# A DLRM tower on one core: the late layers of block 2 behind the last products, the last output in column halves

## The chip, the cores and the metric

The kernel runs on one NeuronCore of a Trainium2 chip. The metric is the device time of one execution in microseconds (us). Three runs of the kernel before took 188.28, 189.24 and 189.46 us, median 189.24. A further execution, the one that the hardware profiler took apart, took 188.94 us.

## What is computed

There are 512 samples. Each has 26 rows of 64 numbers, taken from 26 tables by its ids, and 256 dense numbers. The reference, cut to what matters:

```python
x = layer_norm(dense_t @ Wd.T, gd, bd)                       # 512 x 128
y = layer_norm(einsum('bnd,ed->bne', sparse_t, Ws), gs, bs)  # 26 rows of 128 each
y = layer_norm(einsum('bne,pn->bep', y, Wsi), gsi, bsi)      # over 32 channels
T = concatenate([x[:, None, :], swapaxes(y, 1, 2)], axis=1)  # 33 rows a sample
Z = einsum('bnd,bmd->bnm', T, T)                             # 33 x 33 products a sample
out = layer_norm(Z[:, TRIL_I, TRIL_J] @ Wl.T, gl, bl)        # 528 -> 512
h = concatenate([out * mask, r_dense_t], axis=1)             # first 384 of out count
h = maximum(h @ W_top1 + b_top1, 0.0)                        # -> 512
h = maximum(h @ W_top2 + b_top2, 0.0)                        # -> 256
y = h @ W_top3                                               # -> 1
```

## The kernel before, in words

The five engines' programs are written out by hand and meet at semaphores. Each engine runs its instructions in the order in which they stand.

**Windows.** The samples go through in N = 32 windows of 16. A loop over slots n (`for n in range(SLOTS)`, L473 on DVE, L669 on ACT, L996 on PE) works as a pipeline: in slot n, window n is turned on PE (`turn_rows`), window n-2 is mixed (`mix_rows`), window n-3 goes to channels (`to_channels`, then ACT squares it, L601, and DVE sums it, L404), window n-4 is scaled (`std_of_channels` on ACT, `invert_channels` and `scale_channels` on DVE) and its products are formed on PE (`products`, L826) and copied to SBUF by ACT (`copy_products`, L613). ACT fills the PSUM banks of a coming window with a shift (`seed`, L560), onto which `to_channels` adds. For that the four banks ps 2 to 5 need to have been written by PE once: four products at L752, at the start, do that.

**Gathers.** POOL issues 104 indirect transfers (L277) that fetch the rows. They wait for `idx`, which DVE forms from `ids_sb` and `base_sb` (L313), and these come by the first two transfers of SP's queue (L241, L242).

**Blocks.** Eight windows make a block of 128 samples. There are four, k = 0 to 3 (LAST = 3). A block's late layers are spread over the slots that follow its windows, by `block_at(n, d)`: turning the products into features (DVE L425 and L433; PE `turn_tiles`, L838 and L846; ACT `copy_features`), the output layer (`out_products`, 12 passes over 512 columns, L856, and one of full float32, L862; a full float32 product shows as two passes in the trace, one in float32r as one), its layer norm (DVE L450, L452, L456, L458; ACT `std_of_out`, L643), the turn back (`turn_out`, L895), scale and shift (ACT `affine`, L650), the first layer (`first_layer`, L903), the sum with the dense part (DVE `add_dense`, L465), ReLU, second layer (L935) and third layer (L944). For blocks 0 to 2 this stands inside the slot loop. Block 2 comes at slots 31 to 37, so that its layers stand between and behind the products of the last windows, and the loop has 38 slots for it. Block 3 has code of its own behind the loop: `turn_tiles`, `out_of_last`, `dense_of_last`, one product whose result nobody reads (`keep_clock(1)`), `turn_out`, `first_layer_of_last`, `second_layer_of_last`, `third_layer`. The last transfer (L265) carries the result out.

## Time and profile before

| | |
|---|---|
| runs, us | 188.28, 189.24, 189.46; median 189.24 |
| the profiled execution, us | 188.94 |
| its span in the trace, us | 187.1 |
| PE busy | 159.2 us, 85% |
| DVE busy | 115.9 us, 62% |
| ACT busy | 101.3 us, 54% |
| POOL busy | 100.3 us, 54% |

PE is TensorE's matmul side, PEld its weight load, DVE VectorE, ACT ScalarE, POOL GpSimd, SP SyncE. The span is the time from the first to the last record of the profile; what lies around it is 1.84 us here. Idle time of an engine costs only where the end waits for it. PEclk is the clock that TensorE was granted, as a share of its full 2.4 GHz. A row `L903 MATMUL ... x24` groups 24 passes, with its start, the time from the first's start to the last's end, and in brackets the idle time ahead of it and what ended that.

### The profile page before, as it was taken

The numbers are of one execution on the slowest core, as the hardware profiler recorded it, in microseconds if no ns is written. First come the engines' busy times: TensorE is split into PE (matmuls) and PEld (weight loads), VectorE is DVE, ScalarE is ACT, GpSimd is POOL, SyncE is SP. The second block draws the span as 40 slices with busy tenths as digits, with TensorE's granted clock in tenths as the row PEclk, the third lists the DMA queues.
The fourth block names the chain that finished last, engine by engine and source line by source line (L and its number), as shares of the span: only waits on it lengthen the run. The fifth ranks groups of instructions, "written<-read, shape, count | busy, mean of one in ns | idle before, by whom it ended". The sixth has DMA issues, their size and how long they took to land.

```text
span 187.1 us, 5244 instructions
## 1 busy us (share of the span) xinstructions
PE 159.2 (85%) x2135; PEld 121.9 (65%) x2135; DVE 115.9 (62%) x312; ACT 101.3 (54%) x290; POOL 100.3 (54%) x108
## 2 busy tenths in 40 slices
PE   0797898988888899997998999889899957759975
PEld 0694566656556676775976677677777646746664
DVE  2708657666788996597488767956785673331221
ACT  3103457777678776578457864765676464121021
POOL 2877777777877777777777777777700000000000
PEclk9999999999999999999999999999999995795799
DMA  6813611164111111111111111111100000000000
GB/s 129 300 22 65 271 26 28 32 164 170 32 30 22 32 28 29 27 28 32 25 31 28 32 25 28 31 29 28 25 11 4 0 5 0 2 4 0 0 0 0
DMA packets 6380, 8.29 MB, mean 44 GB/s; under 512 B 3282, under 2 KB 4051, under 8 KB 6228
## 3 DMA queue, kind: packets, MB, share of 16 engines
q0 software_dynamic: 3328, 3.41, 9.5%
q1 hardware_dynamic: 2740, 4.37, 7.3%
q8 instruction: 17, 0.28, 0.7%
q10 hardware_dynamic: 288, 0.17, 0.4%
q14 instruction: 7, 0.06, 0.1%
HBM read 7.95 MB, written 0.00 MB: 42 GB/s over the span
## 4 chain that ended last, share of the span: by engine, by line
PE 44%; POOL 27%; issue 11%; ACT 9%; DVE 5%; DMA 3%; SPq 0%
POOL emb L277 27%; PE ps L856 7%; PE ps L903 6%; PE ps L795 6%; PE ps L809 4%; PE ps L775 4%; PE ps L826 3%; PE ps L935 3%; PE ps L764 2%; ACT zn L650 2%; PE ps L862 2%; DMA emb<-in_tables,idx 2%; ACT vsq L601 2%; PE ps L917 2%; PE ps L838 1%
## 5 line engine op out<-in xcount | busy, mean ns | idle before, releaser
L277 POOL DMA_INDIRECT emb<-in_tables,idx x104 | 100.1, 963 | 34.6 <-issue 30.8
L795 PE MATMUL ps<-mix,es 128*64 128x192 f32 (+5 forms) x320 | 25.2, 279 | 2.4 <-ACT zs L613 2.1
L795 PEld LDWEIGHTS ps<-mix,es 128*64 128x64 f32 x320 | 20.1, 136 | 6.9 <-issue 3.4
L613 ACT ACTIVATE zs<-ps 128x136 f32<-128x136 f32 x32 | 9.1, 285 | 27.9 <-PE ps L826 27.4
L404 DVE TENSOR_REDUCE ss<-vsq 128x16 f32<-128x512 f32 x32 | 21.8, 681 | 3.1 <-ACT vsq L601 2.8
L809 PE MATMUL ps<-u,wg 64*128 64x128 f32 x256 | 23.0, 298 | 0.3
L414 DVE TENSOR_TENSOR T<-ps,r 128x512 f32<-128x512 f32 x32 | 21.7, 679 | 0.1
L775 PE MATMUL ps<-gram,et 128*128 128x128 f32 (+1 forms) x112 | 19.7, 293 | 2.0 <-ACT et L585 1.9
L775 PEld LDWEIGHTS ps<-gram,et 128*128 128x128 f32 x112 | 15.5, 190 | 8.0 <-issue 4.1
L601 ACT ACTIVATE vsq<-ps 128x512 f32<-128x512 f32 x32 | 18.8, 587 | 2.9 <-PE ps L809 2.3
L560 ACT ACTIVATE ps<-shift 128x512 f32<-128x512 f32 x32 | 19.1, 598 | 0.0
L809 PEld LDWEIGHTS ps<-u,wg 64*128 64x128 f32 x256 | 16.9, 186 | 3.1 <-issue 1.3
L826 PEld LDWEIGHTS ps<-T 128*32 128x32 f32 x1024 | 11.3, 111 | 11.5 <-DVE T L414 6.5
L380 DVE TENSOR_TENSOR qe<-ps,emb 128x256 f32<-128x256 f32 (+2 forms) x32 | 11.7, 367 | 10.7 <-PE ps L775 10.1
L826 PE MATMUL ps<-T 128*32 128x34 f32 x1024 | 15.0, 200 | 3.6 <-DVE T L414 3.5
L595 ACT ACTIVATE u<-ps 128x256 f32<-128x256 f32 x32 | 12.2, 382 | 7.6 <-PE ps L795 7.1
L764 PE MATMUL ps<-const_sb,emb 128*128 128x128 f32 x56 | 12.9, 300 | 2.6 <-DVE qe L380 1.8
L585 ACT ACTIVATE et<-ps 128x256 f32<-128x256 f32 x32 | 12.0, 376 | 1.3 <-PE ps L764 1.3
L398 DVE TENSOR_TENSOR es<-emb,rstd 128x256 f32<-128x256 f32 (+2 forms) x32 | 12.0, 376 | 1.1
L590 ACT ACTIVATE std<-var,eps 128x4 f32<-128x4 f32 (+2 forms) x32 | 9.4, 294 | 5.4 <-DVE var L386 4.5
L903 PE MATMUL ps<-zn,w_sb 128*128 128x128 f32 x72 | 10.9, 320 | 1.1 <-ACT zn L650 1.1
L409 DVE RECIPROCAL r<-sd 128x16 f32<-128x16 f32 x32 | 7.9, 247 | 6.1 <-ACT sd L605 6.0
(120 smaller groups left out, 219.7 us busy)
## 6 DMA issues: line engine op xcount, KB each, us to landing
emb<-in_tables,idx POOLq DMA_INDIRECT x104, 2.4
wl_sb<-in_wlt SPq DMA_DIRECT2D x1, 1280.0 KB, 5.7
w_sb<-in_w SPq DMA_DIRECT2D x2, 512.0 KB, 4.8
w_sb<-in_w SPq DMA_DIRECT2D x1, 768.0 KB
dn<-in_dense_t SPq DMA_DIRECT2D x1, 512.0 KB, 4.2
wsi_sb<-in_wsi_rows SPq DMA_DIRECT2D x1, 208.0 KB, 3.3
hot_sb<-in_hot SPq DMA_DIRECT2D x1, 160.0 KB
wd_sb<-in_wdt SPq DMA_DIRECT2D x1, 128.0 KB, 4.8
```

The lines of the kernel that those rows point to most:

```text
L277: nc.gpsimd.indirect_dma_start(emb[:, c % NBUF, t, :], None, tables, bass.IndirectOffsetOnAxis(ap=idx[:, at:at + 1], axis=0),).then_inc(ga ...
L404: nc.vector.tensor_reduce(ss[:, m % 2, :], vsq[:, m % 2, :].rearrange("p (s q) -> p s q", s=WIN), AX.X, ALU.add).then_inc(ss_ok, 1)
L414: nc.vector.tensor_tensor(T[:, c % 2, WIN * w:WIN * (w + 1), 2:C].rearrange("p (h s) q -> p h s q", h=2), vp[m % 2].rearrange("p h (s q) - ...
L560: nc.scalar.activation(vp[m % 2].rearrange("p h (s q) -> p h s q", s=HALF), shift[:, :].unsqueeze(1).unsqueeze(1).broadcast_to([P, 2, HALF ...
L601: nc.scalar.activation(vsq[:, m % 2, :].rearrange("p (h c) -> p h c", h=2), vp[m % 2], ACT.Square).then_inc(sq_ok, 1)
L764: last = nc.tensor.transpose(etp[:, i, :], emb[:, c % NBUF, t:t + 2, :].rearrange("p t d -> p (t d)"), ident)
L775: last = nc.tensor.matmul(qp[:, at:at + 2 - lone, :], et[:, m % 2, i, :], gram[:, D * lone:], start=True, stop=True)
L795: last = nc.tensor.matmul(up[D * h:D * h + D, PROJ * s0:PROJ * (s0 + ns)], es[:, c % 2, t, :], mix[:, t, at:at + ns, :].rearrange("p b q - ...
L809: last = nc.tensor.matmul(vp[m % 2][:, h, at:at + HP // 2], wg[rows, :], u[rows, m % 2, at:at + HP // 2], start=False, stop=(at > 0), skip ...
L826: last = nc.tensor.matmul(gp[32 * j:32 * j + 32, C * g:C * (g + 1)], T[:, c % 2, s, 2:C], T[:, c % 2, s, :], start=True, stop=True)
L856: return nc.tensor.matmul(o_bank[k], rows[:, i, :], part[:, i, :], start=first, stop=False)
L903: last = nc.tensor.matmul(tp[:, i * BLK:(i + 1) * BLK], w1_sb[:, kk, i * P:(i + 1) * P], zn[:, kk, :], start=(kk == 0), stop=(kk == 2))
```

## The change

- The loop has 36 slots. Block 2's `turn_out` stands behind `to_channels(31)`, its `affine` behind `std_of_channels(31)`. Its first layer stands behind the products of window 31, its second layer behind `out_of_last`, its third layer between `turn_out(3)` and block 3's first layer. Its PSUM banks for the second and third layer are other ones.
- On DVE the three transposes of block 3 stand ahead of `add_dense(2)`.
- The output layer of block 3 is done in two halves of 256 columns, in two banks: each pass of 512 columns becomes two of 256. Each half has its own `bn_stats`. The scaling is three instructions of 128 columns, and the turn, its semaphores and the `affine` go block by block of 128 columns.
- The product of `keep_clock(1)` is gone.
- The four products that mark the PSUM banks multiply ones by ones and stand first in PE's program. `ones_1` is filled ahead of `eps`.
- `ids` and `base` are one array and come in one transfer.

PE's program around the end of the window loop; `on` is the normalised output of block 2, `zn` its scaled form, `T` the scaled channels of a window, `h` a hidden layer, ZT the turned products of block 3. Before:

```order
L826 MATMUL ps<-T 32x34 x16
L895 MATMUL ps<-const_sb,on 128x128 x3
L809 MATMUL ps<-u,wg 128x128 x4
L826 MATMUL ps<-T 32x34 x16
L903 MATMUL ps<-zn,w_sb 128x128 x12
L826 MATMUL ps<-T 32x34 x16
L935 MATMUL ps<-h,w_sb 128x128 x8
L944 MATMUL ps<-h,vec 1x128 x2
L838 MATMUL ps<-const_sb,ZT 128x128 x4
L846 MATMUL ps<-const_sb,ZT 32x128 x4
```

All three late layers of block 2 stand between the products of window 29 and block 3's turns (L838). In the change, the same stretch:

```order
L849 MATMUL ps<-T 32x34 x16
L832 MATMUL ps<-u,wg 128x128 x4
L933 MATMUL ps<-const_sb,on 128x128 x3
L849 MATMUL ps<-T 32x34 x32
L942 MATMUL ps<-zn,w_sb 128x128 x12
L861 MATMUL ps<-const_sb,ZT 128x128 x4
L869 MATMUL ps<-const_sb,ZT 32x128 x4
```

The last two windows' products now stand together ahead of block 2's first layer, and block 3's turns follow that layer directly; the second and third layer are no longer here.

PE's program behind the output layer of block 3, in the change:

```order
L921 MATMUL ps<-wl,zf 128x256
L906 MATMUL ps<-wlm_hi,zf_lo 128x256
L926 MATMUL ps<-wlm_hi,zf_lo 128x256
L974 MATMUL ps<-h,w_sb 128x128 x8
L949 MATMUL ps<-h1d,const_sb 128x256 x2
L933 MATMUL ps<-const_sb,on 128x128 x3
L983 MATMUL ps<-h,vec 1x128 x2
```

Block 2's second layer (L974) stands where before only the dense part and the unread product stood, and its third layer (L983) behind the turn of block 3's output.

ACT's program at the same place, in the change:

```order
L629 ACTIVATE zs<-ps 128x136
L621 ACTIVATE sd<-ss,eps 128x16
L668 ACTIVATE zn<-ps,vec 128x128 x3
L629 ACTIVATE zs<-ps 128x136
L645 ACTIVATE zf_hi<-ps 128x256 x2
L655 ACTIVATE zf<-ps 128x128
L673 ACTIVATE h<-h1s 128x512
L659 ACTIVATE osd<-omv,eps 128x1
L678 ACTIVATE h<-ps,vec 128x128 x2
```

The root of window 31's sums (`sd`) is now ahead of block 2's `affine` (`zn`), where it stood behind it and behind a copy of products.

The diff, cut to its core:

```diff
-        ids_sb = sb("ids_sb", [P, NC * TILES], U32)
-        base_sb = sb("base_sb", [P, NC * TILES], U32)
+        ids_sb = sb("ids_sb", [P, 2, NC * TILES], U32)
         idx = sb("idx", [P, NC * TILES], U32)
...
         five_bank = [tp] * LAST + [ps[:, 3, :]]
-        o_bank = [tp] * LAST + [ps[:, 2, :]]
-        on_bank = [[fp] * 3] * LAST + [[ps[:, 3, :], ps[:, 3, :], ps[:, 0, :]]]
+        o_bank = [tp] * LAST
+        o_last = [ps[:, 2, 0:MAXD // 2], fp[:, 0:MAXD // 2]]
+        on_bank = [[fp] * 3] * LAST + [[ps[:, 3, :], tp, ps[:, 0, :]]]
         l1_bank = [[tp] * 4] * LAST + [[ps[:, 4, :], ps[:, 4, :], ps[:, 5, :], ps[:, 5, :]]]
-        l2_bank = [[fp] * 2] * LAST + [[ps[:, 2, :], ps[:, 1, :]]]
-        l3_bank = [tp] * LAST + [ps[:, 3, :]]
+        l2_bank = [[fp] * 2] * (LAST - 1) + [[ps[:, 1, :]] * 2, [ps[:, 2, :], ps[:, 1, :]]]
+        l3_bank = [tp] * (LAST - 1) + [ps[:, 1, :], ps[:, 3, :]]
...
-        SLOTS = N + 6
+        SLOTS = N + 4
         HD = [-1, -1, 0, 0, 1, 1, 2, 2]
...
             k, r = divmod(n - d - (BW + 3), BW)
-            return k if r == 0 and 0 <= k < LAST else None
+            return k if r == 0 and 0 <= k < (LAST if d < 7 else LAST - 1) else None
...
         def _(sp):
-            sp.dma_start(ids_sb[:, :], ids).then_inc(ld_ids, 16)
-            sp.dma_start(base_sb[:, :], base).then_inc(ld_ids, 16)
+            sp.dma_start(ids_sb[:, :, :], ids).then_inc(ld_ids, 16)
             sp.dma_start(wsi_sb[:, :, :], wsi_rows).then_inc(ld_wsi, 16)
...
+            nc.vector.memset(ones_1[:, :], 1.0).then_inc(fill_ok, 1)
             nc.vector.memset(eps[:, :], EPS).then_inc(fill_ok, 1)
-            nc.vector.memset(ones_1[:, :], 1.0).then_inc(fill_ok, 1)
             nc.vector.memset(gram[:, :], 0.0).then_inc(fill_ok, 1)
             nc.vector.memset(T[:, :, :, 1:2], 1.0).then_inc(fill_ok, 1)
-            dve.wait_ge(ld_ids, 32)
-            nc.vector.tensor_tensor(idx[:, :], ids_sb[:, :], base_sb[:, :], ALU.add).then_inc(idx_ok, 1)
+            dve.wait_ge(ld_ids, 16)
+            nc.vector.tensor_tensor(idx[:, :], ids_sb[:, 0, :], ids_sb[:, 1, :], ALU.add).then_inc(idx_ok, 1)
...
                                         ALU.subtract, ALU.mult).then_inc(on_ok, 1)
...
+            def moments_of_last():
+                for h in range(2):
+                    dve.wait_ge(o_done, LAST + 1 + h)
+                    nc.vector.bn_stats(obn[:, h, :], o_last[h]).then_inc(o_bn, 1)
+                dve.wait_ge(o_bn, LAST + 2)
+                nc.vector.bn_aggr(omv[:, :], obn[:, :, :].rearrange("p h s -> p (h s)")).then_inc(o_mv, 1)
...
+            def scale_last():
+                dve.wait_ge(o_sd, LAST + 1)
+                nc.vector.reciprocal(ors[:, :], osd[:, :]).then_inc(o_r, 1)
+                dve.wait_ge(o_r, LAST + 1)
+                for i in range(3):
+                    h, at = divmod(i * BLK, MAXD // 2)
+                    nc.vector.tensor_scalar(on[:, i * BLK:(i + 1) * BLK], o_last[h][:, at:at + BLK], omv[:, 0:1], ors[:, 0:1],
+                                            ALU.subtract, ALU.mult).then_inc(on_ok, 1)
...
             turn_first(LAST, 1)
+            turn_second(LAST)
+            add_dense(LAST - 1)
             low_of_last(0)
-            turn_second(LAST)
             low_of_last(1)
-            moments_of_out(LAST)
-            scale_out(LAST)
-            dve.wait_ge(z_t, LAST + 2)
+            moments_of_last()
+            scale_last()
+            dve.wait_ge(z_t, LAST + 3)
             nc.vector.tensor_scalar(zn[:, 2, :], on_bank[LAST][2][:, 2 * BLK:3 * BLK], gl_c[:, 2:3], bl_c[:, 2:3],
...
         def _(act):
-            act.wait_ge(fill_ok, 1)
+            act.wait_ge(fill_ok, 2)
             nc.scalar.activation(root[:, :], eps[:, :], ACT.Sqrt).then_inc(a_root, 1)
...
                 for i in range(3 if k < LAST else 2):
+                    if k == LAST and i:
+                        act.wait_ge(z_t, k + 1 + i)
                     nc.scalar.activation(zn[:, i, :], on_bank[k][i][:, i * BLK:(i + 1) * BLK], ACT.Identity,
...
                     std_of_channels(n - 4)
+                if n == N + 3:
+                    affine(LAST - 1)
                 k = block_at(n, 4)
...
             copy_five(LAST)
+            relu_first(LAST - 1)
             std_of_out(LAST)
+            relu_second(LAST - 1)
             affine(LAST)
+            copy_y(LAST - 1)
             act.wait_ge(m1_done, LAST + 1)
...
+            pe.wait_ge(fill_ok, 1)
+            for bank in range(2, 6):
+                last = nc.tensor.matmul(ps[:, bank, 0:HP], ones_1[:, :], ones_1[:, :].unsqueeze(1).broadcast_to([P, 2, P]),
+                                        start=True, stop=True)
+            last.then_inc(bits_ok, 1)
             pe.wait_ge(ld_const, 16)
...
             pe.wait_ge(mix_ok, 1)
-            pe.wait_ge(fill_ok, 2)
             nc.tensor.matmul(tp[:, 0:PROJ], ones_1[0:N_TBL, :], wsic[0:N_TBL, 0, :],
                              start=True, stop=True).then_inc(p_sw, 1)
-
-            for bank in range(2, 6):
-                last = nc.tensor.matmul(ps[:, bank, 0:HP], ones_1[0:N_TBL, :], wsic[0:N_TBL, 0:HALF, :],
-                                        start=True, stop=True)
-            last.then_inc(bits_ok, 1)
             pe.wait_ge(a_sw, 1)
...
             def out_of_last():
...
+                half = MAXD // 2
...
+                def part(h, at, first=False):
+                    rows, weights, i = passes[at]
+                    return nc.tensor.matmul(o_last[h], rows[:, i, :], weights[:, i, half * h:half * (h + 1)],
+                                            start=first, stop=False)
...
                 pe.wait_ge(f_ok, 2 * LAST + 1)
                 for at in (0, 1, NQ, NQ + 1):
-                    out_pass(LAST, at, at == 0)
+                    for h in range(2):
+                        part(h, at, at == 0)
                 pe.wait_ge(zlo_ok, LAST + 1)
                 for at in (2 * NQ, 2 * NQ + 1):
-                    out_pass(LAST, at)
-                pe.wait_ge(f_ok, 2 * LAST + 2)
-                for at in (2, 3, NQ + 2, NQ + 3):
-                    out_pass(LAST, at)
-                pe.wait_ge(zlo_ok, LAST + 2)
-                for at in (2 * NQ + 2, 2 * NQ + 3):
-                    out_pass(LAST, at)
-                out_five(LAST).then_inc(o_done, 1)
+                    for h in range(2):
+                        part(h, at)
+                pe.wait_ge(f_ok, 2 * LAST + 3)
+                for h in range(2):
+                    for at in (2, 3, NQ + 2, NQ + 3):
+                        part(h, at)
+                    nc.tensor.matmul(o_last[h], zf5[:, :], wl5[:, half * h:half * (h + 1)], start=False, stop=False)
+                    if h == 0:
+                        pe.wait_ge(zlo_ok, LAST + 2)
+                    part(h, 2 * NQ + 2)
+                    rows, weights, i = passes[2 * NQ + 3]
+                    nc.tensor.matmul(o_last[h], rows[:, i, :], weights[:, i, half * h:half * (h + 1)],
+                                     start=False, stop=True).then_inc(o_done, 1)
             def turn_out(k):
-                pe.wait_ge(on_ok, k + 1)
                 for i in range(3):
+                    if k == LAST or i == 0:
+                        pe.wait_ge(on_ok, k + 1 + i)
                     last = nc.tensor.transpose(on_bank[k][i][:, i * BLK:(i + 1) * BLK], on[:, i * BLK:(i + 1) * BLK], ident)
-                    if k == LAST and i == 1:
+                    if k == LAST:
                         last.then_inc(z_t, 1)
-                last.then_inc(z_t, 1)
+                if k < LAST:
+                    last.then_inc(z_t, 1)
...
                 for kk in range(4):
-                    last = nc.tensor.matmul(fp[:, i * BLK:(i + 1) * BLK], w2_sb[:, kk, i * P:(i + 1) * P],
+                    last = nc.tensor.matmul(l2_bank[k][i][:, i * BLK:(i + 1) * BLK], w2_sb[:, kk, i * P:(i + 1) * P],
                                             h1[:, kk, :], start=(kk == 0), stop=(kk == 3))
...
                     to_channels(n - 3)
+                if n == N + 2:
+                    turn_out(LAST - 1)
                 k = block_at(n, 10)
...
+            for i in range(3):
+                first_layer(LAST - 1, i)
+            first_layer(LAST - 1, 3).then_inc(m1_done, 1)
             turn_tiles(LAST, 0)
...
             out_of_last()
+            second_layer(LAST - 1, 0)
+            second_layer(LAST - 1, 1).then_inc(m2_done, 1)
             dense_of_last()
-            keep_clock(1)
             turn_out(LAST)
+            third_layer(LAST - 1)
             first_layer_of_last()
...
     order = s // BLK * BLK + 32 * (s % 4) + s % BLK // 4
-    a["ids"] = f["ids"][order].reshape(NC * TILES, P).T
-    starts = np.concatenate([[0], np.cumsum(VOCAB)[:-1]]).astype(a["ids"].dtype)
-    a["base"] = np.tile(starts, B).reshape(NC * TILES, P).T
+    ids = f["ids"][order].reshape(NC * TILES, P).T
+    starts = np.concatenate([[0], np.cumsum(VOCAB)[:-1]]).astype(ids.dtype)
+    a["ids"] = np.stack([ids, np.tile(starts, B).reshape(NC * TILES, P).T], 1)
     rows = np.arange(TILES * P).reshape(TILES, P)
...
```

## Rows read from the trace of the kernel before

**Rows 1.** Chain that ended last, in order of time: start us, us, what.
```profile
0.74 0.38 SPq L241
1.17 1.94 DMA base_sb<-in_base
3.68 1.20 POOL emb L277
...
69.31 3.25 DMA emb<-in_tables,idx
72.61 0.44 PE ps L764 x2
```
**Rows 2.** DMA issues: tile, queue, KB each, us from issue to landing.
```profile
const_sb<-in_consts ACTq DMA_DIRECT2D x1, 103.0 KB, 2.7
...
base_sb<-in_base SPq DMA_DIRECT2D x1, 52.0 KB, 1.9
```
**Rows 3.** Timeline of PE, the start and window 13: start us, us, what.
```profile
6.79 3.76 PE L752 MATMUL ps<-wsic,ones 26*128 26x256 f32 x8
...
65.66 0.44 PE L764 MATMUL ps<-const_sb,emb 128*128 128x128 f32 x2 [0.49 <-DMA emb<-in_tables,idx]
```
**Rows 4.** Timeline of all engines, 152 to 164 us.
```profile
152.36 0.60 ACT L560 ACTIVATE ps<-shift 128x512 f32<-128x512 f32 x1
...
153.60 0.55 PE L895 MATMUL ps<-const_sb,on 128*128 128x128 f32 x3 [1.49 <-DVE on L458]
...
154.07 0.82 PE L809 MATMUL ps<-u,wg 64*128 64x128 f32 x8
...
154.94 0.60 ACT L601 ACTIVATE vsq<-ps 128x512 f32<-128x512 f32 x1 [1.76 <-PE ps L809]
155.43 1.15 ACT L650 ACTIVATE zn<-ps,vec 128x128 f32<-128x128 f32 x3
...
156.62 0.33 ACT L605 ACTIVATE sd<-ss,eps 128x16 f32<-128x16 f32 x1
...
162.60 1.68 DVE L425 STREAM_TRANSPOSE ZT<-zs 128x416 f32<-128x416 f32 x2
```
**Rows 5.** Chain that ended last, the end of it: start us, us, what.
```profile
156.63 5.19 PE ps L903 x24
161.82 0.45 PE ps L826 x32
...
163.27 2.07 PE ps L935 x16
...
168.00 0.69 DVE ZT L433
168.73 0.69 PE ps L838 x2
...
170.02 5.29 PE ps L856 x12
175.31 0.87 PE ps L862 x2
...
179.41 2.94 PE ps L917 x24
```
**Rows 6.** Same chain earlier: half of block 1's output passes.
```profile
108.06 1.41 PE ps L856 x6
```
**Rows 7.** Groups by line, the whole span: busy us, mean ns of one.
```profile
L414 DVE TENSOR_TENSOR T<-ps,r 128x512 f32<-128x512 f32 x32 | 21.7, 679 | 0.1
...
L409 DVE RECIPROCAL r<-sd 128x16 f32<-128x16 f32 x32 | 7.9, 247 | 6.1 <-ACT sd L605 6.0
```
**Rows 8.** Stretches: length, busy us of each engine, PEclk, DMA share, GB/s.
```profile
154.00:155.00 1.00, 1.00 (x22) 0.70 (x24) 0.43 (x1) 0.06 (x1) 0.00 (x0) 0.77 0.02 8
...
161.00:162.00 1.00, 1.00 (x35) 0.88 (x36) 0.14 (x1) 0.00 (x0) 0.00 (x0) 0.81 0.00 0
...
170.00:175.00 5.00, 5.00 (x14) 3.94 (x13) 0.42 (x1) 0.55 (x2) 0.00 (x0) 0.50 0.00 0
```

More of the change, by code:

```diff
@@ L85, in pairs, with tower @@
     return out + [(t1 - 2, t1 - 1)] * ((t1 - t0) % 2)
-def tower(nc, tables, ids, base, consts, hot, wst, wsi_rows, gs, bs, pair_shifts, wlt,
+def tower(nc, tables, ids, consts, hot, wst, wsi_rows, gs, bs, pair_shifts, wlt,
           dense_t, wdt, gd, bd, gl, bl, w1, b1, w2, b2, w3, out):
@@ L165, in tower @@
         zf5 = sb("zf5", [P, BLK])
-        obn = sb("obn", [P, 6])
+        obn = sb("obn", [P, 2, 6])
         omv = sb("omv", [P, 2])
@@ L449, in moments_of_out @@
                 dve.wait_ge(o_done, k + 1)
-                nc.vector.bn_stats(obn[:, :], o_bank[k]).then_inc(o_bn, 1)
+                nc.vector.bn_stats(obn[:, 0, :], o_bank[k]).then_inc(o_bn, 1)
                 dve.wait_ge(o_bn, k + 1)
-                nc.vector.bn_aggr(omv[:, :], obn[:, :]).then_inc(o_mv, 1)
+                nc.vector.bn_aggr(omv[:, :], obn[:, 0, :]).then_inc(o_mv, 1)
             def scale_out(k):
@@ L858, in out_five @@
             def out_five(k):
-                pe.wait_ge(f_ok, 2 * k + (2 if k < LAST else 3))
+                pe.wait_ge(f_ok, 2 * k + 2)
                 if k == 0:
```

## The prediction

> **What bounds the kernel.** I read the chain that ended last first. It starts with the ids: SP's first two transfers, the second landed at 1.17 + 1.94 = 3.11 us, then POOL's gathers from 3.68 us on, and it stays with POOL until the gather issued at 69.31 lands and window 15 is turned at 72.61 [rows 1]. PE had waited for a gather at window 13 already, for 0.49 us [rows 3]. From 72.61 on the chain never goes back to POOL: PE has a block's late layers to do beside the windows and falls behind the gathers. So a microsecond won at the start counts in full, and one won on PE before window 13 counts for nothing.
>
> The end I read in the timeline and the chain. Three things stand out. First, PE idles for 1.49 us until block 2's normalised output is there at 153.60 [rows 4], and then the granted clock goes from 2.4 to 1.2 GHz: a share of 0.77 in 154 to 155 puts the fall at 154.54, and 0.81 in 161 to 162 the rise at 161.38 [rows 8]. Block 2's first layer lies in that stretch, so its 24 passes take 5.19 us [rows 5], where block 3's, of the same shape, take 2.94. Second, window 31's products (161.82) stand behind this layer, and everything of block 3 needs them. DVE then transposes, and PE walks through block 2's second and third layer with a wait ahead of each, so that block 3's output passes begin only at 170.02 [rows 5]. Third, with so little to do PE is at half clock again, for all of 170 to 175 [rows 8]: the 12 passes of 512 columns take 5.29 us, 0.44 each [rows 5], where six of block 1's took 1.41, 0.235 each [rows 6].
>
> **The change, part by part.** Times are those of the profiled execution: span 187.1, 188.94 with what lies around it (1.84). The median of the runs, 189.24, is 0.3 above that.
>
> *Ids in one transfer.* The issue at 0.74 [rows 1] now brings 104 KB. If it lands as fast as base's 52 KB, after 1.9 us [rows 2], it is there at 2.64, 0.47 earlier. If it takes the 2.7 us of the constants' 103 KB, it is there at 3.44, 0.33 later. The constants came among other transfers and this one is first, so I take 2.15 us, nearer the base's: 2.9, **-0.2 us**. SP's later transfers go out one issue earlier, which nothing waits for.
>
> *Products of ones first.* Four products, eight passes, 3.76 us [rows 3], leave the middle of PE's start and stand at its head, where PE has nothing else. Behind it up to 3.76 us come earlier, or, if they push the first weights' work back, something under that later. Either way PE meets the gathers by window 13, whose 0.49 us wait covers it: **0**. Without that cover it would be worth up to 3.76 us of gain. The swapped fills of DVE are far below a row's price: 0.
>
> *Products of windows 30 and 31.* Window 31's `to_channels` ran at 154.07, behind the turn that waited until 153.60. It needs only the seed of 152.36, done at 152.96, so it can start at 153.0, and ACT's squares, which waited 1.76 us for it until 154.94, come 1.1 earlier [rows 4]. ACT's root for window 31 was at 156.62, behind the affine of 1.15 us. With the affine behind it I put it at 156.62 - 1.15 = 155.5, done at 155.8; the reciprocal (0.25) and the scaling (0.68) [rows 7] give 156.75. Its products then run at about 156.9 instead of 161.82. The price is on block 2: affine at 155.8 to 156.95 instead of 155.43 to 156.58, and 0.45 us of products [rows 5] ahead of the layer, which starts at 157.3 instead of 156.63. If the clock still falls and rises where it did, 4.1 of its 5.19 us lie at half clock (79%), and the other 21% take 0.6 of 2.94: it ends at 162.0.
>
> *Turning block 3.* DVE's transposes, 1.68 [rows 4] and 0.69 us with a small copy [rows 5], can start at about 157.7 and end at 160.3, under the layer. PE's turns then follow without a wait. From 168.73 to 170.02 a part of them took 1.29 us at half clock, and the first two are as long as the 0.69 that stands there [rows 5]; together 2.0 at half clock, 1.0 at full, and with a latency 1.3. The output passes start at 163.3 instead of 170.02: **-6.7 us**. Block 2's second and third layer, which lay in between, are paid below.
>
> *Output in halves.* Before: 170.02 to 175.31 + 0.87 = 176.18, 6.16 us [rows 5]. Now the work lies behind 161.38, at full clock, and PE has no gap to lose it in. A pass of 256 columns stands in no row: below, half of 0.235; above, all of it, if something other than columns paces it. I take 0.13, as columns pace the pass of 512 (0.44 at half clock against 0.235). 24 x 0.13 = 3.1, and the full float32 part 0.87 as before: 4.0 us, **-2.2 us**, ends at 167.3.
>
> This splits 12 + 2 weight loads into 24 + 4. The Trainium skill, "TensorE: Matmul & The Clock Gate", sections on LDWEIGHTS and on packing, says that a load takes its columns over 1.2 GHz and overlaps running matmuls only for another row group. 
>
> *Between the output and block 3's first layer.* Before, 176.18 to 179.41, 3.23 us: the norm on DVE and ACT, PE mostly waiting. The norm can't be longer now, as the first half's moments run under the second half's passes. But PE has block 2's second layer (2.07 [rows 5]), the dense part (four passes of 256 columns of float32, as much as the two of 512 in 0.87), the turns (0.5, the end of the 0.55 in [rows 4] being latency) and block 2's third layer (four passes, a quarter of the second's, 0.5): 3.9 us, **+0.65 us**. PE's row hides the norm here, and the layer starts at 171.2. The third layer's values are ready, since ACT's ReLU has 1.3 us for it. The unread product that goes away ran under the norm: 0.
>
> *The rest*, 179.41 to 187.1, stays: 7.69 us.
>
> Sum: -0.2 - 6.7 - 2.2 + 0.65 = -8.45. Span 178.65, execution **180.5 us**, 4.5% less.
>
> **The rivals.**
>
> 1. *The clock doesn't fall at 154.5.* PE's idle time ahead of it gets shorter by the earlier `to_channels`. Then block 2's first layer ends at 157.3 + 2.94 = 160.2, the turns wait for DVE until 160.3, the passes start at 161.6: 1.7 less, 178.8. Against it: PE is still idle from 155.1 or so to 156.9. Chance 15%.
>
> 2. *It falls later.* The stretch at half clock was 6.84 us long. If one as long begins only with the idle time ahead of 156.9, it covers PE's dense work throughout and costs 3.4 us in place of the (161.38 - 157.3) / 2 = 2.0 in the forecast: 181.9. Chance 12%.
>
> 3. *Half a pass costs a whole one*, because the weight load or the issue sets its pace: 24 x 0.235 = 5.6, so +2.5, 183.0. For it: no pass of 256 columns of this type is in the trace, and each half loads its weights again. Against it: passes of 128 columns of full float32 run at 2.94 / 24 = 0.12 with a load each [rows 5]. The skill's rule above would be half of this. Chance 8%.
>
> 4. *Window 31's products stay late.* They now stand ahead of block 2's first layer, so what they wait for, PE waits for with all behind it. If ACT's copy of window 30's products or DVE's sum holds the root as the affine did, to 157.5, all moves by 2 us: 182.5. Chance 6%.
>
> 5. *Slower: half clock to the end.* If the rise at 161.38 doesn't come, or the clock falls again at once, the PE work behind it runs at half: 0.6 + 1.3 + 4.0 + 3.9 + 2.94 and two more layers of some 2.5, 15 us, which would give about 195. Each microsecond of that work at half clock costs one, so the sign turns when some 8.5 of these 15 run at 1.2 GHz. Against it: both stretches in the trace ended while PE was working without a gap [rows 8], and it works without one here. Chance 3%.
>
> The forecast itself has 56%. It could also be off by the ids (-0.27 to +0.53 about my value).
>
> **Numbers.** The likeliest case gives 180.5. Its own bounds are the ids and 0.1175 for a half pass (-0.3), so 179.9 to 181.3. The range takes in rival 1 (178.8, less the ids' 0.27) and rivals 2 to 4 up to 183.0 with the 0.3 of the median: 178.4 to 183.4. Rival 5 and mixtures of 3 with 2 or 4 are left out. What this kernel's measurement can tell from no change is about 1%, 187.3 to 191.1: only a mixture with a partly slow clock ends there (3%), and rival 5 above it (3%), so faster 94%.
>
> **What will show it.** POOL's first gather before 3.68. Window 31's products near 156.7, not behind a wait for `affine`; `affine` right behind `sd` on ACT. The granted clock: half from about 154 to 161, then full to the end. Output passes of 256 columns from about 163, about 0.13 us apart. No idle time of PE between the last output pass and block 3's first layer, and that layer starting at about 171. I am wrong if a second half-clock stretch shows behind 162, if passes of 256 columns are 0.2 us or more apart, or if PE waits for window 31's scaling past 158.

## The result, and the profile after

The change made the kernel faster: median 178.55 us (176.20 to 180.77, four runs) against 189.35 us (188.28 to 189.69), ratio 0.9415 with a 95% interval of 0.9326 to 0.9504. It was measured again twice, in the jobs below: 179.91 (179.04 to 181.44) and 179.54 us (179.39 to 182.81). The forecast was 180.5 us with a range of 178.4 to 183.4. The ratio puts the change at 178.2 us against the median that the forecast started from, just below that range; the profiled execution took 178.34 us. Medians here are over all runs, while a ratio leaves out runs more than 1.5% above the fastest of their kernel.

| | before | after |
|---|---|---|
| profiled execution, us | 188.94 | 178.34 |
| span, us | 187.1 | 176.5 |
| PE busy | 159.2 us, 85% | 154.4 us, 87% |
| POOL's first gather | 3.68 | 3.38 |
| window 16 turned on PE | 76.83 | 75.86 |
| `to_channels(31)` starts | 154.07 | 152.27 |
| window 31's products | 161.82 | 155.75 |
| block 2's first layer | 156.63 to 161.82 | 156.19 to 160.5 |
| output passes of block 3 start | 170.02 | 161.44 |
| they end | 176.18 | 165.37 |
| first layer of block 3 starts | 179.41 | 168.81 |
| from there to the end | 7.69 | 7.69 |

The timeline of the change from the place where the order differs. Columns as in [rows 4]: start us, us, engine, line, what, and idle time ahead of it with what ended it.

```profile
152.27 0.71 PE L832 MATMUL ps<-u,wg 64*128 64x128 f32 x8 [1.00 <-ACT ps L576]
...
154.37 0.31 ACT L621 ACTIVATE sd<-ss,eps 128x16 f32<-128x16 f32 x1
154.59 1.14 ACT L668 ACTIVATE zn<-ps,vec 128x128 f32<-128x128 f32 x3
...
155.75 0.51 PE L849 MATMUL ps<-T 128*32 128x34 f32 x32 [1.64 <-DVE T L413]
...
156.19 4.47 PE L942 MATMUL ps<-zn,w_sb 128*128 128x128 f32 x24
...
156.63 1.69 DVE L424 STREAM_TRANSPOSE ZT<-zs 128x416 f32<-128x416 f32 x2 [0.94 <-ACT zs L629]
```

`to_channels(31)` starts when ACT's seed is done, no longer behind the turn. The root `sd` runs ahead of the affine of block 2 (`zn`), where in [rows 4] it stood behind it. So window 31's products follow at 155.75, ahead of the first layer, and DVE transposes under that layer.

The end, from the turns of block 3 on:

```profile
160.50 0.62 PE L861 MATMUL ps<-const_sb,ZT 128*128 128x128 f32 x4
...
161.44 0.73 PE L906 MATMUL ps<-wlm_hi,zf_hi 128*128 128x256 f32 x4
...
162.01 0.63 PE L906 MATMUL ps<-wlm_lo,zf_hi 128*128 128x256 f32 x4
...
162.47 0.63 PE L906 MATMUL ps<-wlm_hi,zf_lo 128*128 128x256 f32 x4
...
165.21 1.95 PE L974 MATMUL ps<-h,w_sb 128*128 128x128 f32 x16
...
166.99 1.03 PE L949 MATMUL ps<-h1d,const_sb 128*128 128x256 f32 x4
...
167.86 0.49 PE L933 MATMUL ps<-const_sb,on 128*128 128x128 f32 x3
...
168.81 2.94 PE L956 MATMUL ps<-zn,w_sb 128*128 128x128 f32 x24
```

None of these rows has idle time in brackets: PE works through from 155.75 to the end of block 3's first layer. Four passes of 256 columns, 162.01 to 162.47, take 0.115 us each, half of [rows 6].
The granted clock, in stretches (length, busy us by engine, then PEclk, DMA share, GB/s), answers to [rows 8]:

```profile
155.00:156.00 1.00, 0.25 (x30) 0.26 (x32) 0.69 (x1) 0.73 (x3) 0.00 (x0) 1.00 0.00 0
156.00:157.00 1.00, 1.00 (x31) 0.93 (x17) 0.37 (x1) 0.28 (x1) 0.00 (x0) 0.50 0.02 8
159.00:160.00 1.00, 1.00 (x9) 1.00 (x9) 0.03 (x1) 0.00 (x0) 0.00 (x0) 0.79 0.00 0
```

It falls to 1.2 GHz at 156.0, 0.25 us after the end of PE's wait of 1.64 us, and is back at 2.4 at 159.4. There is no second fall. Before, 13.7 us of the end ran at half clock: the stretch from 154.54 to 161.38, and a second one from 168.2 to 175.0. The row of before at the second fall, which lies in a wait of 1.68 us:

```profile
168.00:169.00 1.00, 0.27 (x1) 0.27 (x2) 0.68 (x1) 0.00 (x0) 0.00 (x0) 0.60 0.00 0
```

Now it is 3.4 us.

### The profile page after: what moved, and what is told of

It reads as the page before. It is cut to its first block, busy times and chain, and to the rows that moved or that the text cites. A ratio compares the mean times of both kernels' runs of the same rounds, so it can differ in the third digit from the quotient of the medians.

```text
span 176.5 us, 5269 instructions
## 1 busy us (share of the span) xinstructions
PE 154.4 (87%) x2147; PEld 119.5 (68%) x2147; DVE 116.6 (66%) x315; ACT 101.4 (57%) x290; POOL 99.8 (57%) x108
## 4 chain that ended last, share of the span: by engine, by line
PE 42%; POOL 30%; issue 12%; ACT 8%; DVE 5%; DMA 2%
POOL emb L276 30%; PE ps L942 6%; PE ps L818 5%; PE ps L879 4%; PE ps L849 4%; PE ps L832 3%; PE ps L798 3%; PE ps L974 3%; PE ps L787 2%; PE ps L956 2%; PE ps L906 2%; DVE T L413 1%; PE ps L885 1%; ACT vsq L617 1%; PE ps L983 1%
## 5 line engine op out<-in xcount | busy, mean ns | idle before, releaser
L787 PEld LDWEIGHTS ps<-const_sb,emb 128*128 128x128 f32 x56 | 6.0, 140 | 8.5 <-issue 3.6
```

Source lines behind the costliest of these rows:

```text
L787: last = nc.tensor.transpose(etp[:, i, :], emb[:, c % NBUF, t:t + 2, :].rearrange("p t d -> p (t d)"), ident)
```

## The experiments

There were 16 more measurements, of 13 kernels, each of six runs with the profiled one, next to the kernel before. They came in four jobs, each on another chip, so medians are compared within a job, and across jobs only beside the median of before. In those called "clock held", products whose results nobody reads are put into PE's waits (`keep_clock`, given a bank to write to). "At half clock" is the part of the span for which the record shows 1.2 GHz.

| kernel | median us | before in the same job | from, to | at half clock, us |
|---|---|---|---|---|
| the change (again, third) | 179.91, 179.54 | 189.44, 188.46 | 179.0, 182.8 | 3.5 to 17 |
| the change, clock held (twice) | 178.23, 177.23 | 189.44, 188.31 | 176.1, 179.6 | 0 to 10 |
| before, clock held (twice) | 183.99, 184.55 | 189.44, 189.16 | 183.4, 185.8 | 0, once 3.3 |
| change without the halves | 180.44 | 189.44 | 178.8, 182.2 | 3.5 to 17 |
| clock held, block 2's late layers early | 182.09 | 189.16 | 180.5, 182.7 | 0 to 10 |
| the change's tail alone | 180.44 | 188.46 | 179.5, 181.6 | 3.6 to 10 |
| tail alone, clock held | 177.75 | 188.46 | 177.1, 179.5 | 0, once 3.6 |

### Is the gain the clock, or the order?

The rivals were that the clock alone made the gain, since 13.7 us of the end of before ran at half clock, and that the order of the work did. The kernel before with fillers, in the order of its program, with comments added here:

```diff
+                if n == N + 5:
+                    keep_clock(1)           # ahead of third_layer(2)
...
+                if n == N + 3:
+                    keep_clock(2)           # ahead of first_layer(2)
...
+                if n == N + 4:
+                    keep_clock(2, fp)       # ahead of second_layer(2)
...
+                if n == N + 1:
+                    keep_clock(3, fp)       # ahead of turn_out(2)
...
             turn_tiles(LAST, 0)
+            keep_clock(4, fp)
             turn_tiles(LAST, 1)
```

> The kernel before with 12 products whose results nobody reads, put into PE's waits from window 29's products on (3 ahead of turn_out of block 2, 2 ahead of its first layer, 2 ahead of its second, 1 ahead of its third, 4 ahead of block 3's second turn). If the gain of the change were the clock alone, this would come near the change, 178 to 180. If the order of the work is the larger part, as I read it, the clock gives back the 2.3 us of block 2's first layer and 2.4 us of the output passes plus 0.4 of the turns, 5 us: 184 to 185. If the fillers do not hold the clock, it stays at 189.

Measured: 183.99 us, clock full to the end in the profiled run. Its timeline on PE:

```profile
156.01 2.94 PE L903 MATMUL ps<-zn,w_sb 128*128 128x128 f32 x24 [0.29 <-ACT zn L650]
158.89 0.46 PE L826 MATMUL ps<-T 128*32 128x34 f32 x32
...
160.41 2.05 PE L935 MATMUL ps<-h,w_sb 128*128 128x128 f32 x16
...
166.69 0.72 PE L856 MATMUL ps<-wlm_hi,zf_hi 128*128 128x512 f32 x2
...
172.85 0.55 PE L895 MATMUL ps<-const_sb,on 128*128 128x128 f32 x3 [0.95 <-DVE on L458]
173.84 2.94 PE L917 MATMUL ps<-zn,w_sb 128*128 128x128 f32 x24 [0.44 <-ACT zn L650]
```

The first layer takes 2.94 us in place of 5.19 [rows 5], as expected. So holding the clock takes 5.5 us off the profiled span (187.1 to 181.6), and 5.4 and 4.6 off the medians of two jobs. The runs of the kernel before went from 186.14 to 191.49 us in the first of these jobs, so the medians alone fix the size poorly, and the traces carry it. The change with fillers in its own two gaps, of 1.0 us and 1.6 us:

```diff
+                if n == N + 1:
+                    keep_clock(2, fp)       # ahead of to_channels(31)
+                if n == N + 2:
+                    keep_clock(3)           # ahead of window 31's products
```

> The change plus five products whose results nobody reads, two ahead of block 2's turn_out (bank fp) and three ahead of window 31's products (bank tp), in the two places where PE idled for 1.0 and 1.6 us. If what is left of the half clock comes from these two gaps, the granted clock is full to the end in every run, the span is that of the change's quickest run (174.4 us, 176.2 with what lies around it) and the runs lie within 0.5 us of each other. If the fall has nothing to do with the gaps, the time is that of the change, 178.5 with runs spread from 176 to 181, or longer where a filler is in the way.

> The change itself once more, on the same chip as its variants. If the number of microseconds at half clock is what spreads its runs, span minus half of the time at half clock is the same in all of them, near 174.7, whatever the time; if the spread has another cause, it isn't.

```profile
150.08 0.46 PE L849 MATMUL ps<-T 128*32 128x34 f32 x32 [0.25 <-DVE T L413]
150.47 1.13 PE L762 MATMUL ps<-u,wg 128*128 128x256 f32 x4
...
153.31 1.56 PE L762 MATMUL ps<-u,wg 128*128 128x256 f32 x6
155.02 0.46 PE L849 MATMUL ps<-T 128*32 128x34 f32 x32
155.41 2.94 PE L942 MATMUL ps<-zn,w_sb 128*128 128x128 f32 x24
...
159.15 0.74 PE L906 MATMUL ps<-wlm_hi,zf_hi 128*128 128x256 f32 x4
...
166.54 2.94 PE L956 MATMUL ps<-zn,w_sb 128*128 128x128 f32 x24
```

The rows L762 are the fillers. Held, the profiled run took 176.08 us and the median was 1.7 us under the change of the same job. The spread stayed, 176.1 to 179.6, so the first theory holds for the tail and not for the whole run; the start is taken up below. The sum that `after_again` was to test failed too: span less half of the half-clock time was 171.7 to 175.9 over its six runs, not one number. So half-clock time doesn't cost its half everywhere; I put this down to stretches in which PE was ahead of the gathers, which no run tests by itself, and to the one near 8 us, taken up at the end.

With both clocks full the order can be read by itself. From window 29's products (151.12 in before held, 150.08 here) to block 3's first layer it is 173.84 - 151.12 = 22.72 us before and 166.54 - 150.08 = 16.46 us in the change: **the order is worth 6.3 us**. The same stretch without fillers is 179.41 - 151.64 = 27.77 us before and 168.81 - 150.81 = 18.00 in the change, so half clock cost 5.05 us of it before and 1.54 in the change. 6.26 + 5.05 - 1.54 = 9.77, and 9.77 + 0.83 by which the tail began earlier is the 10.6 us. In neither of the two held traces is a filler what the next product waited for: where a filler ends, the values that the next product needs were ready less than 0.2 us ago.

### Which part of the order

The same held change, but block 2's second and third layer ahead of block 3's turns, as before:

```diff
             first_layer(LAST - 1, 3).then_inc(m1_done, 1)
+            keep_clock(2, fp)
+            second_layer(LAST - 1, 0)
+            second_layer(LAST - 1, 1).then_inc(m2_done, 1)
+            keep_clock(1)
+            third_layer(LAST - 1)
             turn_tiles(LAST, 0)
```

> The change with its clock held (five unread products in the two gaps), but block 2's second and third layer ahead of block 3's turns again, as before (with three more unread products in their waits). My theory: the larger part of the order's 7 us is these two layers with their waits going behind block 3's output, where they fill PE's time under the norm. Then block 3's output passes start some 5 us later than in the change with held clock (at about 164 on its scale, against 159.15) and 1 us comes back behind them: span 178 to 178.5. The rival, that window 31's products standing ahead of block 2's first layer are the larger part, makes this within 2 us of 174.3.

```profile
152.40 0.46 PE L849 MATMUL ps<-T 128*32 128x34 f32 x32 [0.25 <-DVE T L413]
...
162.11 2.05 PE L974 MATMUL ps<-h,w_sb 128*128 128x128 f32 x16 [0.58 <-ACT h L673]
...
166.45 0.73 PE L906 MATMUL ps<-wlm_hi,zf_hi 128*128 128x256 f32 x4
...
172.12 0.97 PE L933 MATMUL ps<-const_sb,on 128*128 128x128 f32 x3 [0.88 <-DVE on L473]
173.00 2.94 PE L956 MATMUL ps<-zn,w_sb 128*128 128x128 f32 x24
```

From window 29's products to block 3's first layer: 173.00 - 152.40 = 20.60 us, 4.1 more than in the held change. The output passes start 14.05 us after those products instead of 9.07, 5.0 later, and 0.8 comes back, since PE has no second layer to do behind them and waits for the norm instead (0.88 in the row L933). On the scale of the held change this is a span of 178.4, as my theory had it; its own was 180.7, as its tail began 2.3 us later. The remaining 2.1 us of the order are the difference between this kernel and before held, and the traces split it in two. The output passes start 14.05 us after window 29's products where they started 166.69 - 151.12 = 15.57: 1.5 us, for which I have no other source than window 31's products and DVE's transposes ahead of block 2's first layer and add. From there to block 3's first layer it is 6.55 us instead of 7.15: 0.6 us, which lies behind the output layer's start, where this kernel has the halves and the turn block by block. Neither part was run alone.

### The halves

```diff
-            moments_of_last()
-            scale_last()
+            moments_of_out(LAST)
+            scale_out(LAST)
```
with `out_of_last` and the turn's single wait as in the kernel before.

> The change with block 3's output in one piece of 512 columns again, as before, all else as in the change. My reading: PE has block 2's second layer and the dense part between the output and the turn and had no idle time there, so the halves buy at most 0.2 us and this kernel is the same within 0.3 us. The rival, that the halves are part of the gain by letting the norm's moments start early, makes it 0.5 to 0.9 us slower.

The medians are 180.44 and 179.91, whose runs overlap all over. The traces tell it: from the first output pass to block 3's first layer it is 171.92 - 164.56 = 7.36 us in one piece, and 170.72 - 163.34 = 7.38 in halves (the change again), both at full clock, as their half-clock stretches end at 162.9 and 162.4. First the halves, then the one piece:

```profile
163.34 0.74 PE L906 MATMUL ps<-wlm_hi,zf_hi 128*128 128x256 f32 x4
...
170.72 2.94 PE L956 MATMUL ps<-zn,w_sb 128*128 128x128 f32 x24
```

```profile
164.56 0.73 PE L879 MATMUL ps<-wlm_hi,zf_hi 128*128 128x512 f32 x2
...
167.47 1.02 PE L885 MATMUL ps<-wl,zf 128*128 128x512 f32 x2
168.32 1.95 PE L960 MATMUL ps<-h,w_sb 128*128 128x128 f32 x16
170.11 1.03 PE L935 MATMUL ps<-h1d,const_sb 128*128 128x256 f32 x4
170.97 0.49 PE L919 MATMUL ps<-const_sb,on 128*128 128x128 f32 x3
...
171.92 2.94 PE L942 MATMUL ps<-zn,w_sb 128*128 128x128 f32 x24
```

PE has no idle time here either: the second layer hides the norm of an unsplit output as well. **The halves are worth nothing**, once block 2's layers stand behind them. With these layers ahead, where PE waits for the norm, the 0.6 us above is the most that these traces leave for them.

### The two parts at the start

Here my forecast was 0.2 us for the ids and nothing for the products of ones. Each was added to the kernel before with held clock, whose runs lie closest together:

> The kernel before with its clock held by 12 unread products, once more, as the common ground of the next two: 183.4 to 184.7 us, full clock in the tail.

> The kernel before with its clock held, plus ids and base in one transfer. POOL's first gather starts at 3.3 to 3.4 us instead of 3.7 to 4.0, and that alone should be seen: 0.3 us quicker than the same without it. The rival, that this part also explains the 0.8 us by which the change was ahead at window 16, makes it 0.8 quicker.

> The kernel before with its clock held, plus the four products of ones at the head of PE's program. PE should reach window 0 some 1.8 us earlier and lose this at the gathers' wait around window 13: the same time within 0.2 us. The rival, that PE's earlier start is worth something up to window 16, makes it 0.5 or more quicker.

Measured: 184.55 us (183.98 to 184.71) without, 184.75 (184.44 to 185.40) with the ids in one transfer, 185.22 (184.16 to 186.38) with the products of ones. Neither gained, and both expectations of the theory and of its rival missed. The ids did bring the first gather forward, to 3.45 us from 4.41. But the DMA issues (KB, us to landing) and PE's timeline of the one and the other show what came with it:

```profile
const_sb<-in_consts ACTq DMA_DIRECT2D x1, 103.0 KB, 2.9
...
4.85 0.45 PE L743 MATMUL ps<-const_sb,wc 128*128 128x128 f32 x1 [4.85 <-DVEq L317]
...
55.14 0.33 PE L764 MATMUL ps<-const_sb,emb 128*128 128x128 f32 x1
...
66.30 0.44 PE L764 MATMUL ps<-const_sb,emb 128*128 128x128 f32 x2 [1.64 <-DMA emb<-in_tables,idx]
```

```profile
const_sb<-in_consts ACTq DMA_DIRECT2D x1, 103.0 KB, 4.6
...
5.97 0.48 PE L741 MATMUL ps<-const_sb,wc 128*128 128x128 f32 x1 [5.97 <-DMA const_sb<-in_consts]
...
56.44 0.33 PE L762 MATMUL ps<-const_sb,emb 128*128 128x128 f32 x1
...
65.87 0.44 PE L762 MATMUL ps<-const_sb,emb 128*128 128x128 f32 x2
```

With one transfer fewer ahead of it SP issues the 208 KB of wsi at the time when ACT issues the constants, and these land after 4.6 us instead of 2.9. PE's first product waits for them, PE is 1.3 us late at window 10, and at window 13 it no longer waits for a gather. The chain that ended last shows what this means. With the ids alone it holds no gather at all, and starts so:

```profile
1.32 4.60 DMA const_sb<-in_consts
5.97 0.49 PE ps L741
```

The same goes for all four traces with one transfer and without the products of ones at the head (with the swap described below it starts with wst's transfer), while in the other 14 the chain starts with the ids and runs through 46 to 55 gathers. So the earlier ids can't come through there, because PE's own start bounds the kernel.

Nor is that all. In this pair the kernel with the ids is still 0.34 us ahead at window 16 (77.19 against 77.53) and 0.09 behind at window 29's products. From the one to the other these four traces take 75.3 to 75.4 us, and so do three of the eight with both parts of the start; the other five take 74.8 to 75.0 and the six with two transfers 74.8 to 74.9. In the slower ones PE's weight loads of `mix_rows` stand still at three places, near 94, 103 and 111 us, for 0.2 to 0.3 us, with nothing in the trace that ends the wait. The cause of this 0.4 us is open.

To test the part that the late constants play, they were issued ahead of wst on ACT's queue:

```diff
-            act.dma_start(wst_sb[:, :], wst).then_inc(ld_wst, 16)
             act.dma_start(const_sb[:, :], consts).then_inc(ld_const, 16)
+            act.dma_start(wst_sb[:, :], wst).then_inc(ld_wst, 16)
```

> The kernel before with held clock, ids in one transfer, constants ahead of wst: with the ids alone 184.75 against 184.55 without. If the constants' lateness ate the gain, 183.9 to 184.3; if not, 184.7.

> The change's tail with held clock and ids in one transfer, bank products in the middle again, constants ahead of wst. Without the swap PE's first product was at 5.66 and windows up to 12 ran on PE's own pace, 1 us late, with no wait for a gather, 178.3 us in all. With the constants early, PE waits for a gather around window 13 again and the earlier gathers go through: 177.2 to 177.7, the quickest of all medians. If late constants were not what ate the gain of the ids, it stays at 178.3.

> The change with its clock held by five unread products, once more: constants land 4.6 to 5 us after their issue, PE's first product of the weights at 6.0 to 6.6 us, 176.1 to 179.6 us in all.

> The same with the constants' transfer issued ahead of wst's on ACT's queue. If the constants were late because they are behind wst and meet SP's transfer of wsi, they land by 4 us, PE's first weights' product moves from about 6.3 to about 4.9 (the end of the products of ones), and nothing comes of it at the end, since PE then waits for gathers longer: same time. If the lateness has another cause, PE's first product stays at 6.

The constants landed after 2.3 us, but now wst was late:

```profile
wst_sb<-in_wst ACTq DMA_DIRECT2D x1, 64.0 KB, 4.4
...
6.64 0.45 PE L741 MATMUL ps<-const_sb,wc 128*128 128x128 f32 x1 [6.64 <-DVEq L315]
...
57.07 0.33 PE L762 MATMUL ps<-const_sb,emb 128*128 128x128 f32 x1
```

So the swap didn't bring the gain that I expected: 185.04 us for the kernel before held, in another job, and PE's first product came later still. The held tail with two transfers, with one, and with one and the swap has its first product at 4.3, 5.7 and 6.7 us, window 16 at 76.24, 76.71 and 77.86, spans of 175.2, 176.2 and 177.3 and medians of 177.75, 178.32 and 179.06 us, the last in another job and the first two with runs that overlap. So time follows PE's first product where the chain starts with it. That the transfer issued second on ACT's queue is the late one, once the ids come in one transfer, is shown in both orders. That wsi's makes it late was only argued: the constants also took 4.2 us with the products of ones alone, where ACT issues a little later, and 4.0 in one trace of five with the old start. With the products of ones at the head (the held change) a later first product costs nothing: it comes at 6.55 us and, with the swap, at 7.29, and the medians of the same job are 177.23 and 176.98 us.

The rest of the start:

> The change a third time, as the common ground of the next three: 178 to 180 us by its median, runs spread from 176 to 181, with one to four stretches of 3.4 us at half clock.

> The change without its two parts at the start: ids and base in two transfers again, the four bank products in the middle of PE's start again. My theory: these two parts gain nothing, and the products of ones cost something, since PE, ahead of the gathers, idles longer for them around windows 12 to 15 and its clock falls there. Then this is 0.3 to 1 us quicker than the change. The rival, that the two parts gain the 0.8 us by which the profiled change was ahead at window 16, makes it 0.5 to 0.8 slower.

> The change's tail, without the two parts at the start, with five unread products in the two gaps before block 2's first layer. If the early start of PE was what let the clock fall in the middle of the run, every run is now at full clock as with the kernel before and held clock (184.5): the gain of the order, 6.3 us, taken from there gives 178.2, and if the first gather's place adds nothing it is 177.5 to 178.3 with a spread of 0.8 us. The rival, that the falls are chance, leaves a spread of 3 us as in the change with fillers (176.1 to 179.6).

> The same with ids and base in one transfer: the same time within 0.3 us if the gathers' start is covered by PE's own pace, 0.3 us quicker if it goes through.

The tail alone (180.44) was not quicker than the change (179.54 in the same job), against my theory, and by these spreads not clearly slower either. Held, it came to 177.75, all but one run at full clock throughout, though spread over 2.4 us where I expected 0.8, and with the ids to 178.32, neither the same within 0.3 us nor quicker.

So the two parts of the start undo each other's harm: the ids make PE late and the gathers early, the products of ones make PE early. Together they measure as nothing that these spreads can tell. What they seem to change is the clock. PE is early and waits for the gathers, in the change 1.66 us at window 13 where [rows 3] have 0.49, and four of the nine traces with the products of ones at the head show a fall of the clock between 42 and 71 us, within 1.6 us of the end of such a wait or in it. None of the nine without them does. The long wait alone doesn't settle it: the clock stayed up behind 1.66, 1.65 and 1.65 us in three traces with these products, and behind 1.64 us in one without. The mean clock of every run points the same way. In one job three of the six runs of before held with the products of ones have 6.6 to 10.3 us at half clock and the other three 3.3 to 3.7, and the twelve without them, with and without the ids, have none; where in these runs it lies is known only for the profiled one (from 8.2 to 11.6).

```profile
64.74 0.44 PE L787 MATMUL ps<-const_sb,emb 128*128 128x128 f32 x2 [1.66 <-DMA emb<-in_tables,idx]
```

## Why the prediction came out as it did

The mechanism came as forecast: window 31's products ahead of block 2's layer (155.75 in place of 161.82), one stretch at half clock where there were two, and no idle time of PE behind the output layer. What failed is a size. The step is the term of -6.7 us up to block 3's output passes, which measured -7.75, because it took the stretch at half clock from the trace of before, and next to it the -0.2 us of the ids, in whose place the tail began 0.83 us earlier. Point by point, with 0.83 us added to the times of after where they are compared with times of before, since its tail began that much earlier.

- **Ids, -0.2 us: wrong step.** The tail began 0.83 us earlier (window 29's products at 150.81 against 151.64), yet this was not the ids' gain: with them alone the kernel isn't quicker. Window 16 was turned anywhere from 75.2 to 77.9 us over the 18 traces, of kernels alike up to there but for the start; the longest of POOL's first gathers, 0.94 to 1.7 us each, come in other places every time. The bound that I took for the ids, from landing times, left this spread out, and it left out that the queue behind the ids moves too: "which nothing waits for" was false if it is what makes the constants late, or with the swap wst, as one of them was in every trace with one transfer. And "one won at the start counts in full" held only where PE came early enough to wait for gathers: with the ids alone the chain has no gather in it.
- **Products of ones, 0:** right as far as the spreads can tell, and the cover named, the gathers' wait at window 13, is where the trace shows it. That a longer wait may cost clock was missed.
- **Windows 30 and 31, then block 2's layer.** Forecast 153.0, 155.5, 156.9 and 157.3 for `to_channels`, root, products and layer; measured 153.1, 155.2, 156.6 and 157.0. The layer was to end at 162.0 and ended at 161.3: I left the half clock where before had it, from 154.54 to 161.38, with 4.1 us of it under the layer. It came at 156.0 and lasted 3.42 us, 3.2 of them under the layer. In the change again it lasted 6.84 us, and the layer took 5.46.
- **Turns:** 0.94 us measured, 1.3 forecast. With the point above the term of -6.7 us measured -7.75. This is the mis-sized term that carries most of the miss, and its error is three small ones of the same sign: the layer's start 0.3, its length 0.4, the turns 0.4. The two other traces of the change show that the term is not one number. From window 29's products to the output passes it is 18.38 us before, and 10.63, 11.76 and 12.58 in the three, with 3.42, 6.84 and 10.24 us at half clock in the tail: -7.75, -6.62 and -5.80.
- **Output in halves, -2.2 us:** measured -2.23, all of it from the full clock. The pass took 0.115 us where I took 0.13.
- **Between output and first layer, +0.65 us:** measured +0.21, 3.44 against 3.23. I had added latencies that overlap: the second layer counted with the 2.07 us of its row, while from the end of the output passes to the next group it took 166.99 - 165.37 = 1.62.
- **The rest:** 7.69 us, as forecast.

Sum: -0.83 - 7.75 - 2.23 + 0.21 = -10.6 us, the 187.1 - 176.5 of the spans. The rivals: the first, no fall of the clock, did happen, in one of the four first runs, at 176.20 us and not at 178.8, since it stood on the same terms. The second, a stretch at half clock that covers more of PE's dense work, shows in the change again, from 155.6 to 162.4. Its span is 2.0 us longer, 1.1 of it from there and 0.8 from ahead of the tail. The third, a half pass as dear as a whole, is refuted by 0.115 us. The fourth and fifth did not show. The low end of the range had room for one rival alone, on top of terms that were each rounded up: it took in the first rival and the ids' 0.27 us, and left out the 0.3 us of a half pass at 0.1175, which would have put it at 178.2. The 181.3 given as the upper bound of the likeliest case is also more than its terms add up to, 180.5 + 0.53. How much of this is the draw, the change again shows. There the same four terms are -0.06, -6.62, -2.21 and +0.20, and the span of 178.5 us is nearly the 178.65 of the forecast. That is luck as well, since half clock came there from 155.6 to 162.4, as in the second rival, while the turns were shorter than forecast.

A kernel quicker than the change is among the runs: the change with five fillers in its two gaps, 178.23 and 177.23 us in two jobs, 0.9408 and 0.9412 of the medians of before in them, where the change itself had 0.9430, 0.9497 and 0.9527 in its three.

## What to carry to other kernels

Look for late layers of an earlier block that stand between two steps of the last block's chain: behind that chain's longest product they fill a wait instead of making one, here for 4.1 us. A wait of 1 to 2 us on PE can cost more than itself: in these traces, the stretch near 8 us apart, the clock fell in or within 1.6 us behind waits of 1.0 to 2.2 us, though not at every one, and the work that followed ran at half. Unread products in the waits took 5 us off the kernel before and 1.5 off the change's tail. And a transfer taken out of a queue moves every later one. Here another queue's second transfer landed some 2 us later in all traces with that change; why is not shown, so look at both queues.

## What the runs showed of the hardware that I had not expected

- **One program, several clocks.** The kernel before ran in 186.14 us with 3.3 us at half clock and in 191.49 with 17.1, on one chip in one job. The change's profile shows one fall at 156.0; in its third measurement the clock fell at 151.5 and was back at 161.8. A term that rests on where the clock falls in one trace is one draw of several.
- **The record of the clock is silent at the start.** Over 1 to 5 us of the change it says full:

```profile
1.00:5.00 4.00, 3.78 (x8) 2.50 (x8) 1.91 (x9) 1.22 (x2) 1.31 (x2) 1.00 0.76 228
```

  but the eight passes of 256 columns took 3.78 us there, 0.47 each, whereas four of the same shape at L949 took 0.87 from the first's start to the next group's at full clock, 0.22 each. So the start runs at 1.2 GHz unrecorded. A fall that a trace shows near 8 us needn't be a loss against before: in the change again, where one is recorded from 8.8 to 12.2, the 16 passes of `wd_sb` from 8.5 on take 3.53 us, and in the kernel before, whose record shows none there, 3.78.
- **A second transfer on a queue can land 2 us later than it did.** The constants landed 4.3 to 5.1 us after their issue in the nine traces with one transfer of ids and the old order on ACT's queue, and 2.7 to 3.0 in four of the five traces with the old start. What changed next to them is when SP issues wsi; that this is the cause is not shown.
